# Row maxima negated directly behind the last of them, and the key image stored and loaded in other blocks

### What is the reference?

```python
q = (x @ wq + bq).reshape(B, Nq, 16, 8)
k = (ctx @ wk + bk).reshape(B, Nk, 16, 8)
v = (ctx @ wv + bv).reshape(B, Nk, 16, 8)
scores = einsum('bqhd,bkhd->bhqk', q, k) / sqrt(8)      # masked in one unit
out = einsum('bhqk,bkhd->bqhd', softmax(scores), v).reshape(B, Nq, 128) @ wo + bo
```

### Which lines change?

The step "neg" was one entry in the list for three engines: VectorE negates and splits the maxima, TensorE transposes them, ScalarE copies them. VectorE's part becomes a step of its own, "negate", which the planner must take as soon as the job's last maximum is in the list. The key image in DRAM is ordered by parity of the head first; the columns of the key weights are permuted on the host to match. One store of 128 rows becomes two of 64 rows into contiguous memory; each load reads 48 rows, flattened, where it read 6 x 8. Two of the planner's estimates change with a constant sum.

```diff
-KEYS_US, KEY_SPLIT_US, RESCALE_US = 14.0, 14.0, 13.0
+KEYS_US, KEY_SPLIT_US, RESCALE_US = 16.0, 12.0, 13.0
...
-        maxima.append(("neg", u, s, g))
+        maxima += [("negate", u, s, g), ("neg", u, s, g)]
...
+        if kind == "neg":
+            return [("negate", *at)]
...
-        if step[0] == "neg":
-            ready = max(ready, now["dve"] + NEG_US + HOP)
-        if step[0] in ("take", "ctx_split", "ctx_ratio", "add_bias"):
+        if step[0] in ("negate", "take", "ctx_split", "ctx_ratio", "add_bias"):
             return max(ready, now["pe"])
...
-        if kind == "neg":
+        if kind == "negate":
             now["dve"] += NEG_US
+            ended[step] = now["dve"]
+            return
...
+        if maxima and maxima[0][0] == "negate":
+            chosen = [option for option in found if option[5] is maxima][0]
...
-        k_images = [nc.dram_tensor(f"k_image{u}", [len(PRODUCTS), 2 * HD, PAIRS, NCP], BF16, kind="Internal").ap() for u in STACK_OF]
+        k_images = [nc.dram_tensor(f"k_image{u}", [2, len(PRODUCTS), HD, PAIRS, NCP], BF16, kind="Internal").ap() for u in STACK_OF]
...
-                            dst = k_images[n][product].rearrange("h a n -> a h n")
-                            sp.dma_start(dst, k_parts[:, part, :]).then_inc(k_stored, 16)
+                            for par in range(2):
+                                dst = k_images[n][par, product].rearrange("d a n -> (d a) n")
+                                sp.dma_start(dst, k_parts[64 * par:64 * (par + 1), part, :]).then_inc(k_stored, 16)
...
-                                 k_images[n][:, par * HD:(par + 1) * HD].rearrange("m d a n -> m d (a n)")).then_inc(k_loaded[u], 16)
+                                 k_images[n][par].rearrange("m d a n -> (m d) (a n)")).then_inc(k_loaded[u], 16)
...
-            def neg(step):
+            def negate(step):
...
+KEY_ORDER = [(2 * pair + par) * HD + d for par in range(2) for d in range(HD) for pair in range(PAIRS)]
...
+        a[name] = np.concatenate([a[name][..., KEY_ORDER], a[name][..., D:]], axis=-1)
```

More of the change, by code:

```diff
@@ L297, in plan @@
         if maxima:
-            options.append((1 if maxima[0][0] == "neg" else 2, 1, maxima))
+            options.append((1 if maxima[0][0] in ("negate", "neg") else 2, 1, maxima))
         if bias_steps:
@@ L705, in _ @@
                     sp.wait_ge(st_full, TURN_AT[("scores", 1, HALVES - 1, GROUPS - 1, CT - 1)] + 1)
-                sp.wait_ge(k_stored, 16 * len(PRODUCTS) * (n + 1))
+                sp.wait_ge(k_stored, 16 * 2 * len(PRODUCTS) * (n + 1))
                 for par in range(2):
@@ L1295, in ctx_keys @@
                 if n and c == 0:
-                    act.wait_ge(k_stored, 16 * len(PRODUCTS) * n)
+                    act.wait_ge(k_stored, 16 * 2 * len(PRODUCTS) * n)
                 out_T(step, c, [kf, k_parts[:, 0, :]], bias=units[u]["k"][1])
@@ L1579, in neg @@
                     ring_is_read(dve, ("max", u, s, g, GP - 1, 1, CHUNKS - 1))
-                if NEG_AT[step]:
-                    before = [k for k, n in NEG_AT.items() if n == NEG_AT[step] - 1][0]
+                if NEG_AT["neg", u, s, g]:
+                    before = [k for k, n in NEG_AT.items() if n == NEG_AT["neg", u, s, g] - 1][0]
                     dve.wait_ge(ring_full, RING_AT[before] + 1)
@@ L1621, in _ @@
                         "proto_logits": proto_logits, "proto_mix": proto_mix,
-                        "gates": make_gates, "biases": make_biases, "max": maximum, "self_max": self_max, "neg": neg,
+                        "gates": make_gates, "biases": make_biases, "max": maximum, "self_max": self_max, "negate": negate,
                         "query": lambda step: split(step, 0, units[step[1]]["q"][1]),
@@ L1687 @@
     shared = constants()
+    for name in ("L1_xcond_W_kvc", "L1_xcond_b_kvc", "L2_xcond_ca_wk", "L2_xcond_ca_bk", "L3_xcond_Wkv", "L3_xcond_bkv"):
+        a[name] = np.concatenate([a[name][..., KEY_ORDER], a[name][..., D:]], axis=-1)
     a["L0_xcond_WqT"], a["L0_xcond_WkT"] = a["L0_xcond_Wq"].T, a["L0_xcond_Wk"].T
```

### Where does the old version spend its time?

One profiled execution on the slowest core, in us unless ns is written; L12 is line 12 of the kernel. 1 busy time (PEld: TensorE's weight loads), 2 busy tenths in 40 slices (PEclk: granted clock), 3 DMA queues, 4 the chain that ended last, 5 costly groups with the idle time before them and its releaser, 6 DMA issues.

```text
span 503.4 us, 15516 instructions; the slowest of 8 cores (488.1 to 503.4 us)
## 1 busy us (share of the span) xinstructions
PE 458.1 (91%) x6224; PEld 314.4 (62%) x6224; DVE 323.2 (64%) x849; ACT 290.1 (58%) x417; POOL 72.2 (14%) x90
## 2 busy tenths in 40 slices
PE   5799989896999998999869899999899999999987
PEld 3588858554576664676656566656566656665654
DVE  7632475646679795760266459889668977797900
ACT  3510463754116684959764442587676778577874
POOL 7161067707000000000061000000000000000000
PEclk9867787876578897999999789998889989999999
DMA  7983014334433000000023330000000000000000
GB/s 207 312 272 46 0 51 149 87 87 139 161 101 77 11 4 2 3 1 4 1 58 141 100 85 14 3 3 3 3 1 4 3 3 3 1 3 3 10 1 8
DMA packets 5577, 27.23 MB, mean 54 GB/s; under 512 B 789, under 2 KB 1942, under 8 KB 4648
## 3 DMA queue, kind: packets, MB, share of 16 engines
q1 hardware_dynamic: 5510, 26.24, 17.9%
HBM read 18.72 MB, written 7.52 MB: 52 GB/s over the span
## 4 chain that ended last, share of the span: by engine, by line
PE 70%; ACT 10%; DMA 9%; DVE 5%; issue 3%; POOL 2%; SPq 0%; DVEq 0%
PE banks L1128 17%; PE banks L1144 14%; PE banks L1082 12%; PE banks L1107 9%; DMA k_stack<-k_image 6%; ACT probs L1348 3%; PE banks L982 2%; PE banks L1063 2%; PE banks L1152 2%; DMA k_image<-k_parts 2%; ACT q_stack L1341 2%; DVE chunk_max L1564 1%; PE banks L900 1%; POOL kf L792 1%; PE banks L880 1%
## 5 line engine op out<-in xcount | busy, mean ns | idle before, releaser
L1564 DVE TENSOR_REDUCE chunk_max<-banks 128x1 f32<-128x401 f32 (+1 forms) x384 | 194.5, 567 | 46.0 <-PE banks L1082 45.2
L1348 ACT ACTIVATE probs<-banks 128x1024 f32<-128x1024 f32 (+1 forms) x172 | 171.4, 1021 | 59.5 <-PE banks L1107 57.2
L1144 PE MATMUL banks<-zeros 128*128 128x256 bf16 (+7 forms) x718 | 111.5, 285 | 17.7 <-ACT o_sums L1353 12.4
L1128 PE MATMUL banks<-probs,v_ones 128*16 128x128 f32 (+1 forms) x2752 | 115.9, 290 | 5.3 <-ACT probs L1348 4.5
L1082 PE MATMUL banks<-k_stack,q_stack 64*128 64x401 bf16 (+1 forms) x384 | 111.7, 357 | 2.0 <-DMA k_stack<-k_image 0.8
L1144 PEld LDWEIGHTS banks<-zeros 128*128 128x128 bf16 (+1 forms) x718 | 66.6, 104 | 42.0 <-issue 23.6
L1128 PEld LDWEIGHTS banks<-probs,v_ones 128*16 128x16 f32 (+1 forms) x2752 | 62.8, 99 | 38.8 <-ACT probs L1348 19.7
L1107 PE MATMUL banks<-q_stack,k_stack 64*128 64x128 bf16 (+1 forms) x1248 | 74.1, 223 | 0.4 <-ACT q_stack L1341 0.2
L1082 PEld LDWEIGHTS banks<-k_stack,q_stack 64*128 64x128 bf16 x384 | 33.3, 95 | 39.5 <-issue 30.4
L1107 PEld LDWEIGHTS banks<-q_stack,k_stack 64*128 64x128 bf16 (+1 forms) x1248 | 49.9, 97 | 12.3 <-issue 9.6
L782 POOL TENSOR_TENSOR x<-x,biases 128x128 f32<-128x128 f32 x12 | 5.5, 456 | 308.5 <-DVE xn L1422 308.5
(11 more groups left out here) (187 smaller groups left out, 458.2 us busy)
## 6 DMA issues: line engine op xcount, KB each, us to landing
k_image<-k_parts SPq DMA_DIRECT2D x18, 400.5 KB
k_stack<-k_image SPq DMA_DIRECT2D x6, 1201.5 KB
main_weights<-in_weights_main SPq DMA_DIRECT2D x1, 2304.0 KB, 11.0
const_bits<-in_const_bits SPq DMA_DIRECT2D x1, 1536.0 KB, 21.6
k_stack<-in_weights_proto SPq DMA_DIRECT2D x1, 1408.0 KB, 17.7
k_stack<-in_weights_sequence SPq DMA_DIRECT2D x1, 1284.5 KB, 11.8
k_stack<-in_fixed_rows SPq DMA_DIRECT2D x6, 200.2 KB
ctx_rows<-in_ctx SPq DMA_DIRECT2D x1, 832.0 KB, 14.1
```

Source lines behind the costliest of these rows:

```text
L1128: ins = pe.matmul(ob[32 * j:32 * j + VW, half(par)], vx[VALUES_OF[u]][0:r, t, 2 * (GP * g + j) + par, :], probs[0:r, PROBS_AT[made] % 2, a ...
L1144: pe.matmul(ob[:, T:T + cols], zeros[rows_of, 0:D], zeros[rows_of, 0:cols], start=False, stop=False, skip_group_check=True)
L1348: act.activation(p[0:r, :], buf[0:r, :], ACT.Exp, scale=SCALE8).then_inc(st_read, 1)
L1564: dve.tensor_reduce(chunk_max[:, j, par, c:c + 1], buf[:, 0:min(MXW, NC - c * MXW)], AX.X, ALU.max).then_inc(ring_read["dve"], 1)
```

### What were the times without the change?

| | |
|---|---|
| time, median of 3 | 509.32 us |
| profiled execution, its time / span | 505.24 us / 503.4 us |
| spans of the cores | 488.1 to 503.4 us |
| granted TensorE clock of the cores | 0.882 (core 4, the slowest) to 0.944 |
| busy: TensorE, VectorE, ScalarE, GpSimd | 458.1, 323.2, 290.1, 72.2 us |
| TensorE waits for neg_cols | 1.8 us in 2 waits |
| TensorE waits for k_stack's load | 0.8 us in 1 wait |
| stores k_image<-k_parts | 18 of 400.5 KB |
| loads k_stack<-k_image | 6 of 1201.5 KB |
| load of main_weights, for comparison | 2304.0 KB, landed after 11.0 us |

### Did it help?

New time over old: 1.0146, so slower.

The changed kernel took 514.88 us (median of 4 runs, 512.55 to 516.68) beside 508.87 us for the kernel before in the same comparison. The ratio is 1.0146 with a 95% interval of 1.0085 to 1.0207: slower by 1.5%. In some executions the cores of one die get a lower clock and the time is some per cent longer; the ratios compare executions without that, while the medians take in all. The profiled execution took 516.68 us, with spans of 504.9 to 514.4 us and granted clocks of 0.868 to 0.886 on the eight cores.

The account below looks back on a forecast made before the run. The prediction took TensorE as the bound, busy 458.1 of 503.4 us. It summed 509.3 - 1.8 (first cross maximum) - 1.7 (clock) = 505.8 us and predicted 506.0 us, range 501.0 to 511.5 us.

Parts of the forecast that it names:

- TensorE sets the pace and only its waits count: Whole kernel: TensorE busy 458.1 of 503.4 us, other engines 323.2 us or less; the change pays only where TensorE waits.
- the load and the store get shorter: Key stack transfers: load from 32.39 us to 12 to 16 us, store to half of its 9.47 us.
- the shorter transfer costs nothing, since most of it is hidden behind unit 0: Keys landing near 100 instead of 120.8 us; almost all hidden, as the first cross maximum waited only 0.81 us.
- both waits at the first cross maximum go away: Early negation removes the transpose's 1.36 us wait and the load's 0.81 us; ScalarE's query stack copy then ends last.
- The 1.8 us: Gain at the first cross maximum, starting near 119.1 us instead of 120.88 us.
- The price of the load's wait, 0.81 us: At the first cross maximum: TensorE's wait for the key stack load, taken as only 0.81 us.
- the whole 3.5 us that were forecast: Both gains together: 1.8 us at the first cross maximum and 1.7 us from the clock.
- a shorter hole gives back clock: After the hole in TensorE's work, 14 us ran at clock 0.50; full clock returns up to 7 us, a quarter counted, 1.7.
- The way to the slower side: New order shifts maxima and scores, opening holes; another 14 us at half clock costs about 4 us net: 512 us; slower 0.22.

### Why was the prediction wrong?

It forecast 506.0 us (501.0 to 511.5) and a faster kernel; measured were 514.88 us and a ratio of 1.0146. The main cause is that the load of the key stack, spread from 6 DMA engines over 16, delays the DMA packets that bring TensorE its own instructions, and TensorE stands still in front of three blocks of its program, on one core four (a block is 256 instructions). The numbers: pauses with no releaser of 8.0 us in the mean over the cores, where the kernel before has 0.7 us or less; with the loads alone put back on 6 engines the pauses fall to 0.3 to 2.9 us and the kernel takes 0.990 of the time before (0.978 to 1.002); with only the changed order of steps it takes 0.985 (0.976 to 0.995).

- **That TensorE sets the pace and only its waits count** was right. It is also why 8 us of standing still became a loss at once.
- **That the load and the store get shorter** was right in direction. The load of the two halves took 32.39 us and was put at 12 to 16 us. One half landed in 17.9 us as a median, and on the slowest core the second landed 21.3 us after it was issued. The store was put at half of 9.47 us and landed in 4.7 us.
- **That the shorter transfer costs nothing, since most of it is hidden behind unit 0**, is the step that failed. The transfer was judged by when its data land, and not by what else goes over the same engines meanwhile. The page listed an "instruction" queue with 54 packets and 0.88 MB. In the kernel before, the packet for the first of the stopped blocks came 1.8 to 2.9 us late; with the new load it came 9.4 to 12.1 us late, against a slack of one block, 9 to 11 us there. The prediction put this cost at nothing; it measured 8.0 us of pauses on a core.
- **That both waits at the first cross maximum go away** was right: neither the wait of 1.36 us for the negation nor the one of 0.81 us for the load is there after. The 1.8 us did not come as such. The estimate kept the order around the maximum, while the new list puts unit 0's last scores before it, and on the slowest cores it starts at 125.65 us instead of 120.88 us.
- **The price of the load's wait, 0.81 us**, was read on one core. In the kernel before, TensorE waited for it 4.5, 3.7, 1.9 and 4.0 us on cores 0, 1, 2 and 6, 0.8 us on core 4, and not at all on the other three. The row of core 0:

```profile
PE banks L1082 <- DMA k_stack<-k_image: 4.5, 1, 4.5
```

With the changed order alone, and the load as slow as before, this wait is gone on seven cores (3.7 us on one), and the wait for the negation on all. So the shorter transfer won almost nothing that the order had not. The order alone made the kernel faster, 498.92 beside 505.40 us, by more than the whole 3.5 us that were forecast. These two kinds of wait shrank from 3.8 to 0.5 us in the mean over the cores; where the rest comes from is not shown, and a part may be chance in the clock, as the spans of cores with a clock near 0.89 are only up to about 5 us apart.
- **That a shorter hole gives back clock** did not hold for the full change. TensorE's clock stood at 0.50 for 61.9 us on a core in the mean before, for 55.5 us with the order alone and for 76.8 us in the full change. The full change is about 15 us above the order alone (1.0146 against 0.9854 of 509 us). In the two traces the mean span is 507.9 beside 496.1 us. Of these 11.8 us, 6.3 us are more idle time of TensorE, and 5.5 us are a longer busy time for the same 6,215 matmuls, 455.2 beside 449.7 us at a mean granted clock of 0.880 beside 0.894. That the pauses are what lowered the clock is argued from the low stretch behind the first of them, not shown by a run of its own.
- **The way to the slower side** that was named, holes from the new order of steps, was the wrong one: the order is what made the kernel faster. Its figure of 512 us also lay outside the stated range, and it is not the sum of the terms given (505.8 + 4 is 509.8).

### What carries over to other kernels?

A long, fully unrolled program is itself a stream over the DMA engines. Before a transfer is spread over more engines, see whether anything waits for it: here it was 0.8 us on the slowest core and at most 4.5 us on another, the changed order removed nearly all of it without a faster load, and the faster load cost 8.0 us. Read such a wait on all cores before pricing it. When an engine stops in the middle of a step with "issue" as the reason, look at the instruction queue's packets and count instructions to the stop; if the stops recur at the same instruction on several cores, whole multiples of 256 apart, give the bulk transfer fewer engines or a place in which the engine is not due a block.

### What did the runs show of the hardware that was not expected?

- TensorE's next block of 256 instructions began to be fetched only when it entered the one before (1.1 and 1.6 us after, for block 5 with the old kind of load), so its look-ahead was one block. For block 4 that was 117 matmuls or 9 to 11 us.
- The packet waited 10 us and more although the load's pieces were only 3.2 KB: cutting 25.6 KB rows into eight did not let it through earlier (10.8 against 10.0 and 10.4 us).
- The same 2.4 MB took 37.8 us with six loads of 8 rows for each half (DMA share 0.49) and 30.0 us as 6 x 8 rows (share 0.35 to 0.37).
- With 8 of 16 engines occupied one block came 13.4 us late, more than with 16. With 6 occupied, the same block was 1.1 us late, while another one was 7.6 us late and made a pause of 2.0 us.
- An access pattern that is written as 6 x 8 rows in a contiguous image ran as one of 48: the load landed in 18.4 us, not in about 30. One unused row behind every eight kept it at 6.
